# Closing steps of a five-layer graph network: the normalised rows written by GpSimd instead of ScalarE

## The edit

In the four closing phases with a norm, the instruction that writes `y * scale + offset` to `x_new` moves from ScalarE to a new GpSimd block, one instruction for each window. GpSimd waits for the group's `scale` and `offset` and, where a layer follows, for the window's transpose. ScalarE keeps the copies, the square roots and the scaled projections; these now wait for `scale` themselves, and for the normalised row only in the relations layer, whose `y` lies in `nt`, the buffer that the projection overwrites.

```diff
--- before.py
+++ after.py
@@ -1194,6 +1194,16 @@
                     stores += 1
             sp.wait_ge(stored, 16 * stores)
 
+        @block.gpsimd
+        def _(gp):
+            if norm:
+                for w in range(WINDOWS):
+                    gp.wait_ge(scales_ready, group_of(w) + 1)
+                    if following:
+                        gp.wait_ge(turned, w + 1)
+                    gp.tensor_scalar(x_new[:, w, :], y[:, w, :], scale[:, w:w + 1], offset[:, w:w + 1], ALU.mult, ALU.add)\
+                        .then_inc(normed, 1)
+
         @block.tensor
         def _(pe):
             if not following:
@@ -1240,15 +1250,12 @@
                 act.copy(xt[:, w % TURNED, :, :].rearrange("p k e -> p (k e)"), turn_ps[w % TURNED][:, 0:2 * P])\
                     .then_inc(turned_out, 1)
 
-            def normalise(w):
-                act.wait_ge(scales_ready, group_of(w) + 1)
-                act.activation(x_new[:, w, :], y[:, w, :], ACT.Identity, bias=offset[:, w:w + 1], scale=scale[:, w:w + 1])\
-                    .then_inc(normed, 1)
-
             def take_h(w):
                 act.wait_ge(h_done, w + 1)
                 if norm:
-                    act.wait_ge(normed, w + 1)
+                    act.wait_ge(scales_ready, group_of(w) + 1)
+                    if kind == "relations":
+                        act.wait_ge(normed, w + 1)
                     act.activation(nt[:, w, :], h_ps[w % TURNED][:, 0:NTC], ACT.Copy, scale=scale[:, w:w + 1]).then_inc(h_taken, 1)
                 else:
                     act.copy(nt[:, w, :], h_ps[w % TURNED][:, 0:NTC]).then_inc(h_taken, 1)
@@ -1267,8 +1274,6 @@
                         done += 1
                     if norm and w == lo:
                         root(i)
-                    if norm:
-                        normalise(w)
                     if following:
                         take_h(w)
```

## The computation

```python
x = _layernorm(x + relations(x, Wf, Wb, loop_weight, biases, edge types))
x = _layernorm(x + attention_8_heads_with_edge_features(x))
h = elu(attention_4_heads(x)); h = elu(attention_4_heads(h)); x = _layernorm(x + h)
x = _layernorm(x + attention_8_heads(x))

def _layernorm(x, axis=-1, eps=1e-05):
    m = jnp.mean(x, axis=axis, keepdims=True)
    v = jnp.var(x, axis=axis, keepdims=True)
    return (x - m) / jnp.sqrt(v + eps)
```

## Where the time went without the edit

| what | value |
| --- | --- |
| device time, median of 3 | 4814.5 us (4813.12 to 4814.65) |
| the profiled execution: its time, its span | 4820.46 us, 4818.7 us |
| TensorE matmul busy | 3294.4 us (68%) |
| VectorE busy | 3372.9 us (70%) |
| ScalarE busy | 857.5 us (18%) |
| GpSimd busy | 2650.4 us (55%) |
| normalised rows on ScalarE, all four closing phases | 58.1 us in 100 instructions |
| scaled projections on ScalarE | 36.5 us in 75 instructions |
| copies of turned rows on ScalarE | 35.3 us in 100 instructions |

### Profiler output for the unedited kernel

How to read it: one execution, slowest core, us unless ns; L and a number is a source line. 1 busy time by engine, 2 the same in 40 slices (tenths; PEclk the granted TensorE clock), 3 DMA queues, 4 the chain that set the end, 5 groups by cost and what they waited for, 6 DMA issues and landing times. The chain is left out here.

```text
span 4818.7 us, 60913 instructions
## 1 busy us (share of the span) xinstructions
PE 3294.4 (68%) x12590; PEld 1945.4 (40%) x12590; DVE 3372.9 (70%) x8429; ACT 857.5 (18%) x1843; POOL 2650.4 (55%) x2683
## 2 busy tenths in 40 slices
PE   7999899997666647676767735655555655456664
PEld 2444455554444434444444423333333332233332
DVE  6588766666555547777787747877667777477777
ACT  2222100002666542122121300000100000300001
POOL 4000177776777727453533167775177774377772
PEclk9999999998888877787888867877777777677777
DMA  5322366666666655343534265665266664466664
GB/s 181 143 99 96 121 205 202 201 197 187 199 196 197 185 137 163 109 141 99 142 103 102 82 182 174 195 185 145 91 183 173 190 190 110 134 176 193 191 177 111
DMA packets 414647, 757.28 MB, mean 157 GB/s; under 512 B 81954, under 2 KB 232805, under 8 KB 414217
## 3 DMA queue, kind: packets, MB, share of 16 engines
q0 software_dynamic: 127872, 354.77, 28.1%
q1 hardware_dynamic: 271860, 346.53, 21.9%
q10 hardware_dynamic: 14610, 52.65, 2.7%
HBM read 576.61 MB, written 177.01 MB: 156 GB/s over the span
## 5 line engine op out<-in xcount | busy, mean ns | idle before, releaser
L709 POOL DMA_INDIRECT rows<-dram_nodes,src_idx x1760 | 1695.0, 963 | 1138.3 <-issue 501.8
L1718 PE MATMUL att_sum_ps<-rows,att_onehot 128*128 128x265 f32 (+1 forms) x3520 | 1172.7, 459 | 55.4 <-ACT rows L1760 31.6
L1928 DVE TENSOR_TENSOR acc<-acc,att_sum_ps 128x265 f32 (+1 forms) x1760 | 748.6, 425 | 169.9 <-PE att_sum_ps L1718 130.5
L884 POOL DMA_INDIRECT fwd_rows<-dram_rel_table_f,fwd_idx x440 | 433.3, 985 | 598.3 <-ACTq L746 464.6
L1913 DVE TENSOR_TENSOR rows<-rows,att_weight_ps 128x256 f32<-128x256 f32 x1760 | 718.8, 415 | 13.2 <-ACT att_weight_ps L1758 12.4
L1718 PEld LDWEIGHTS att_sum_ps<-rows,att_onehot 128*128 128x128 f32 x3520 | 600.1, 209 | 315.6 <-DVE rows L1913 119.5
L884 POOL DMA_INDIRECT bwd_rows<-dram_rel_table_b,bwd_idx x440 | 417.5, 949 | 148.7 <-issue 125.5
L934 PE MATMUL bwd_sum_ps<-bwd_rows,bwd_onehot 128*128 128x257 f32 x880 | 297.8, 495 | 189.2 <-DMA bwd_rows<-dram_rel_table_b,bwd_idx 161.7
L1613 PE MATMUL att_sum_ps<-att_nt_part,att_hot_t 128*128 x1320 | 238.5, 186 | 248.7 <-DVE rows L1913 122.9
L323 PE MATMUL group_out_ps<-group_w_f,rel_xt 128*128 128x512 f32 x800 | 373.3, 598 | 0.0
L907 PE MATMUL fwd_out_ps<-w_b,rel_xt 128*128 128x512 f32 x800 | 363.1, 597 | 14.4 <-DVE fwd_rows L989 14.4
(11 more groups left out here) (288 smaller groups left out, 4117.5 us busy)
## 6 DMA issues: line engine op xcount, KB each, us to landing
att_onehot<-dram_hot SPq DMA_DIRECT2D x440, 256.0 KB
att_hot_t<-dram_hot_t SPq DMA_DIRECT2D x440, 128.0 KB
dram_rel_table_f<-rel_stage ACTq DMA_DIRECT2D x100, 512.0 KB, 2.6
dram_rel_table_b<-rel_stage SPq DMA_DIRECT2D x100, 512.0 KB
dram_hot<-bwd_hot SPq DMA_DIRECT2D x110, 256.0 KB
rows<-dram_nodes,src_idx POOLq DMA_INDIRECT x1760, 3.3
dram_hot_t<-bwd_hot_t SPq DMA_DIRECT2D x110, 128.0 KB
dram_nodes<-nt SPq DMA_DIRECT2D x20, 660.0 KB
```

Of the source, the lines that this page charges most:

```text
L709: gp.indirect_dma_start(out=rows[:, k % 2, t * STEP + j, 0:width], out_offset=None, in_=table, in_offset=bass.IndirectOffsetOnAxis(ap=idx[ ...
L884: gp.indirect_dma_start(out=rows[:, at * STEP + j, 0:FEAT], out_offset=None, in_=table, in_offset=bass.IndirectOffsetOnAxis(ap=idx[:, tile ...
L1718: pe.matmul(sum_ps[j][:, 0:width], onehot[:, t % RING, j, :], rows[:, half, t * STEP + j, 0:width], start=True, stop=True).then_inc(sum_ma ...
L1928: v.tensor_tensor(a, a, sum_ps[j][:, 0:width], ALU.add).then_inc(sum_taken, 1)
```

## Timing with the edit

About level: a run takes 0.44% less time than it did.

The changed kernel takes 4793.1 us (median of 6, 4781.3 to 4801.6) against 4814.6 us for the kernel before (median of 6, 4809.9 to 4820.5). The ratio is 0.9956, with a 95% interval of 0.9941 to 0.9971: 21 us faster, clear of the noise.

The account below looks back on a forecast made before the run. ScalarE was taken to bound the projecting closing phases, with TensorE next in layers 0 and 1. Terms: 12 us off there, 4 off in layer 3, 3 added in the last phase; 13 us faster, 4801.5 us (4793 to 4811).

Parts of the forecast that it names:

- Main cause: Closing phases that project: ScalarE sets the pace at 7.3 us a group; without the normalising it has 4.3 us.
- The size of the gain in layers 0 and 1: Closing phases of layers 0 and 1: TensorE becomes the bound at 1.3 us a window; 6 us off each.
- The prediction's own sum: Layers 0 and 1: five ScalarE groups, 36 us, against 21 TensorE windows and a last scaling, about 28.5 us.
- the gap term: Layers 0 and 1: allowance for gaps and hand-overs, after which 6 us was taken off each phase.
- Behind the second convolution of layer 2: Its closing phase: extra exponentials and VectorE's own work keep part of the gain; 4 us off, chiefly in the last two groups.
- The last phase: Nothing is projected; GpSimd needs 8 to 9.5 us for ten windows from its fourth group, adding 2 to 4 us.
- VectorE's instructions keep their length: VectorE instructions running beside the GpSimd ones should keep their length; no time was added for it.
- The strongest way to the other side: GpSimd takes some 2 us a window, a group 10 us instead of 7.3: about 4880 us; slower was given 0.06.

## Afterwards

### Why the prediction was right in direction and in range, and where it was wrong in size

The prediction was 4801.5 us (4793 to 4811), 13 us faster; measured were 4793.1 us, 21 us faster. That is 0.1 us inside the low edge of the range, with single executions from 4781.3 to 4801.6 us, so that it fell inside was luck; the direction and the cause were not.

**Main cause, right.** The gain comes from taking the normalised rows out of ScalarE's queue in the closing phases of layers 0 and 1, which went from 49.1 to 39.4 us and from 53.6 to 43.3 us. There ScalarE set the pace, at 7.4 us for a group of five windows. The row held 0.70 us of its queue in each window: a 0.60 us instruction, and a projection behind it that had to wait for its semaphore. Without it ScalarE has 3.67 us of work a group, and groups take 5.7 us. With GpSimd used in those two phases alone the kernel took 4795.3 us, 19.2 us of the 21. With the rows left on ScalarE but both parts of their burden cut (each row written behind the projection, and in layer 1 only one of its 256 columns, the others left unnormalised), groups also fell to 5.5 to 5.7 us and the phase of layer 1 from 53.6 to 45.2 us. That is the same cause shown without GpSimd.

**The size of the gain in layers 0 and 1, wrong: 6 us forecast for each, 9.7 and 10.3 measured.** The prediction took 1.3 us a window for TensorE from its busy time in the kernel before, 6.53 us a group, as if that were its work. It was not: while TensorE is held up, the four projection matmuls of a window show 1.18 us, and 1.08 us when it runs without pause; a group's 31 or 32 matmuls then take 5.68 us, 1.14 us a window at the same clock. Over the 21 windows that TensorE paces, 0.16 us each is 3.4 us a phase, the greater part of the miss. The Trainium skill says in "Perfetto Trace Analysis", "Identifying the Most-Contended Engine", that matmul busy time is no good measure of headroom and names weight-load busy time, beside the share of peak arithmetic, instead. The traces agree on both: weight loads took 4.72 us a group before and 4.70 after in layer 0, while matmul busy time fell from 6.62 to 5.68. The prediction's own sum was 36 less 28.5, 7.5 us, of which it gave up 1.5 us to gaps. (21 windows at 1.3 us and a last scaling of 0.49 us are 27.8 us, not 28.5.) The gaps came: 21 windows at 1.14 us and a last scaling are 24.4 us, and from the first instruction that used a scale to the end of the last scaled projection it was 26.2 us in layer 0 and 26.4 us in layer 1, where it had been 35.7 us in both. So the gap term was sized about right, and TensorE's rate was not.

**A term that was missing.** From the last store's issue to the next phase's first VectorE instruction it was 7.3 us before and 6.3 us after in layer 1, and 5.9 and 4.9 in layer 0. The traces show what the end of the phase hangs on: the last store of rows, not the last store of projections. In layer 1 before (start us, us):

```profile
2780.13 0.36 SPq L1179 DMA_DIRECT2D dram_x<-acc  x1
2780.71 0.36 SPq L1192 DMA_DIRECT2D dram_nodes<-nt  x1
...
2787.99 5.60 DVE L1772 MEMSET acc<- 128x6650 f32 x1 [6.71 <-issue]
```

and after:

```profile
2758.74 0.36 SPq L1179 DMA_DIRECT2D dram_x<-acc  x1
2760.34 0.36 SPq L1192 DMA_DIRECT2D dram_nodes<-nt  x1
...
2766.62 5.60 DVE L1777 MEMSET acc<- 128x6650 f32 x1 [5.71 <-issue]
```

From the store of rows to the next phase it is 7.9 us in both, and so it is in layer 1 of every kernel measured but one, whether the rows' store went out 0.4, 0.6 or 1.6 us ahead of the other. The exception led by 2.7 us; there the other store ended last, 5.9 us behind its issue. GpSimd writes the last rows while the last projections are still being made, so their store now goes out 35.4 us into the phase instead of 45.7: that is the phase's 10.3 us.

**What paces those phases now.** In layer 0 TensorE: it is busy 5.68 of 5.68 us, while VectorE idles 0.7 us a group. In layer 1 the two are nearly tied: VectorE's group takes 5.74 us with no idle time. When GpSimd writes one column only (the others left unnormalised), VectorE's group takes 5.54 us, but the phase shrinks by just 0.5 us, to 42.8, because TensorE's group takes 5.69 us.

**Behind the second convolution of layer 2 ("layer 3" in the prediction), right: 4 us forecast, 3.3 measured.** The gain came where it was put, in the last two groups. VectorE's wait for the last square root fell from 1.60 to 0.28 us, and the time that ScalarE takes to scale the last group from 6.0 to 4.2 us. VectorE's long wait one group earlier hardly moved, 5.58 to 5.30 us: between the groups ScalarE loads two tables at 1.28 us each around its exponential, and nothing of that was moved. The gain hangs on the freed wait: with the changed kernel's projections made to wait for GpSimd's rows here too, the phase took 81.7 us, no less than the 81.0 us before; in layer 1 the same edit cost only 0.8 us (44.1 instead of 43.3).

**The last phase, wrong in size: 2 to 4 us forecast, 0.7 measured.** The forecast priced GpSimd at 0.8 to 0.95 us a window, by 1280 columns in 3.44 us and an estimated fixed part. It takes 0.54 us when undisturbed, hardly more than ScalarE's 0.51 in a row. Its fourth group ended at 4787.2 us, before the fifth was ready at 4787.5, so no queue formed.

**"VectorE's instructions keep their length", wrong.** The forecast put this at nothing and gave no row for it; what the last phase did lose is mostly VectorE time. In the kernel before, the VectorE instructions that ran beside GpSimd's read one operand from PSUM and took 0.42 us. In the closing phases VectorE reads two operands from SBUF, and here is one group of layer 1 (timeline, start us, us):

```profile
2745.29 1.73 DVE L1358 BATCH_NORM_STATS2 fin_stats<-acc 128x6 f32<-128x256 f32 x5
...
2745.47 4.00 POOL L1204 TENSOR_SCALAR acc<-acc,fin_scale,fin_offset 128x256 f32<-128x256 f32 x5 [1.73 <-DVE fin_offset L1371]
...
2747.64 1.49 DVE L1329 TENSOR_TENSOR acc<-acc,fin_den 128x1280 f32<-128x1280 f32 x1
...
2749.17 1.65 DVE L1332 TENSOR_TENSOR acc<-acc,rows 128x1280 f32<-128x1280 f32 x1
...
2751.21 2.70 POOL L1204 TENSOR_SCALAR acc<-acc,fin_scale,fin_offset 128x256 f32<-128x256 f32 x5 [1.74 <-DVE fin_offset L1371]
```

Beside `bn_stats`, which reads one operand, GpSimd's windows keep their pace. The last one meets the two-operand instruction at 2747.64 and ends only after it, so that five windows take 4.00 us instead of 2.70, and VectorE's next two-operand instruction takes 1.65 us instead of 1.49. The Trainium skill says the same in "SBUF — State Buffer", "Who interferes with whom": a VectorE instruction with two SBUF inputs contends with a GpSimd instruction that reads SBUF, the ports that the two engines share are an exclusive lock, and the order of issue decides who blocks. The trace agrees: GpSimd's last window, which would have ended at 2748.2, ended at 2749.5, behind VectorE's instruction. The view by source line (ns, least, median and longest) shows a longest GpSimd window of 1899 ns where the median is 555:

```profile
L1204 POOL TENSOR_SCALAR acc<-acc,fin_scale,fin_offset x75: 548/555/1899, 2734.0 to 4789.6; 128x256 f32<-128x256 f32 x75
```

The price was small: 0.16 to 0.24 us a group, since most of the blocking fell on GpSimd, which had time to spare.

**The strongest way to the other side** was a GpSimd of 2 us a window. It reaches 1.9 us only for a blocked window; the mean is 0.79 us in the three attention phases and 0.59 in layer 0.

### What to carry to other kernels

Price the next bound by what the engine needs when nothing holds it up, not by its busy time while it is starved: a starved TensorE here showed 6.6 us for 5.7 us of work. In a queue that is full, count the distance from one start to the next: an instruction with a dependent one right behind it held 0.70 us of the queue for 0.60 us of work, and writing the row behind the projection instead of ahead of it, with all work left on ScalarE, took 4.5 us off layer 1's phase (53.6 to 49.1), where the change took off 10.3. Before work goes to GpSimd, look at what VectorE reads at that time: instructions with two SBUF operands blocked it here, so give it work that has slack, and let nothing on the critical path wait for it. And look at which store ends a phase: here an earlier last row counted, and not an earlier last projection.

### What the runs showed of the hardware that was not expected

- The fixed part of an instruction is large on both engines: on ScalarE 128x1 takes 0.38 us and 128x256 0.60; on GpSimd five instructions of 128x1 take 1.60 us and five of 128x256 take 2.70.
- GpSimd's 1280 columns of another `tensor_scalar` in this kernel take 3.44 us, 2.7 ns a column; here the 255 further columns cost 0.22 us, 0.9 ns a column. The traces do not say what makes the two differ.
- A semaphore wait between two instructions of the same ScalarE queue moves the second one's start from 0.49 to 0.70 us after the first's.
